# The last layer of a four-layer megakernel joined to the feed-forward, with its weights and first rows made in the feed-forward's last block

**Profiler page.** One profiled execution on the slowest core, in us unless ns is written; L12 is line 12 of the kernel. 1 busy time (PEld: TensorE's weight loads), 2 busy tenths in 40 slices (PEclk: granted clock), 3 DMA queues, 4 the chain that ended last, 5 costly groups with the idle time before them and its releaser, 6 DMA issues. The chain is left out here.

```text
span 1288.1 us, 16700 instructions
## 1 busy us (share of the span) xinstructions
PE 1170.8 (91%) x6137; PEld 715.2 (56%) x6208; DVE 715.8 (56%) x1374; ACT 583.2 (45%) x1047; POOL 338.5 (26%) x366
## 2 busy tenths in 40 slices
PE   4879999999989999999998799999999999299995
PEld 4535534543543433344535577788788787256663
DVE  4378598688678897788713643331421300655654
ACT  5425456465547677857574443211111111134443
POOL 1214114112220231211034554111211111115554
PEclk9989999999989999999999999999999999699998
DMA  4451502400140420303120222300200100500304
GB/s 157 97 83 55 94 18 42 108 17 18 29 87 1 107 34 18 75 18 67 28 99 26 73 66 87 107 22 1 98 1 1 66 1 1 150 28 5 126 0 130
DMA packets 71567, 72.15 MB, mean 56 GB/s; under 512 B 39826, under 2 KB 45226, under 8 KB 71468
## 3 DMA queue, kind: packets, MB, share of 16 engines
q1 hardware_dynamic: 67284, 60.35, 18.8%
q0 software_dynamic: 3152, 8.63, 2.1%
q10 hardware_dynamic: 1056, 2.16, 0.5%
HBM read 51.86 MB, written 18.87 MB: 55 GB/s over the span
## 5 line engine op out<-in xcount | busy, mean ns | idle before, releaser
L1125 DVE TENSOR_REDUCE mx<-bank 128x1 f32<-128x512 f32 (+2 forms) x576 | 364.6, 684 | 98.5 <-PE bank L1317 54.7
L1048 ACT ACTIVATE PT<-ST 128x512 f32<-128x512 f32 x576 | 311.4, 600 | 106.4 <-PE ST L1393 62.4
L1314 PE MATMUL bank<-KS,QS 125*128 125x512 bf16 (+2 forms) x896 | 204.1, 309 | 12.5 <-DMA QS<-q_scratch 4.2
L1393 PE MATMUL ST<-QS,KS 128*128 128x512 bf16 x527 | 185.0, 383 | 9.1 <-DMA QS<-mparts 3.3
L1407 PE MATMUL PO<-PT,V 128*32 128x512 f32 x1152 | 152.8, 604 | 1.4 <-ACT PT L1048 1.0
L1694 DVE TENSOR_TENSOR f_h<-f_h,f_pair 128x512 f32<-128x512 f32 (+1 forms) x44 | 30.2, 687 | 207.5 <-ACT f_h L1643 207.5
L1314 PEld LDWEIGHTS bank<-KS,QS 125*128 125x128 bf16 x896 | 78.5, 99 | 113.3 <-DVE mx L1125 33.5
L56 PE MATMUL f_pair<-f_xT,gw 128*128 128x512 f32 (+1 forms) x352 | 140.0, 398 | 0.0
L58 PE MATMUL f_pair<-f_xT,gw 128*128 128x512 f32 (+1 forms) x352 | 137.9, 392 | 0.0
L57 PE MATMUL f_pair<-f_xT,gw 128*128 128x512 f32 (+1 forms) x352 | 137.9, 392 | 0.0
L1643 ACT ACTIVATE f_h<-f_pair 128x512 f32<-128x512 f32 (+1 forms) x44 | 26.3, 598 | 218.9 <-PE f_pair L58 218.8
(11 more groups left out here) (208 smaller groups left out, 1806.6 us busy)
## 6 DMA issues: line engine op xcount, KB each, us to landing
QS<-q_scratch SPq DMA_DIRECT2D x96, 128.0 KB
l_x<-x_dram SPq DMA_DIRECT2D x12, 512.0 KB, 4.1
q_scratch<-QP SPq DMA_DIRECT2D x36, 128.0 KB, 1.9
xres<-_attn_hidden_states_dram POOLq DMA_DIRECT2D x16, 256.0 KB, 3.1
x_dram<-xout POOLq DMA_DIRECT2D x16, 256.0 KB, 2.4
xin<-x_dram SPq DMA_DIRECT2D x4, 1024.0 KB, 7.6
f_xsum<-x_dram SPq DMA_DIRECT2D x4, 1024.0 KB, 7.2
x_dram<-f_xsum SPq DMA_DIRECT2D x4, 1024.0 KB, 4.6
```

The costliest lines, as they stand in the source:

```text
L1048: act.activation(PT[:, quad % PT_RING, n % 4, :], ST[:, n % ST_RING, :], ACT.Exp).then_inc(p_done, 1)
L1125: v.tensor_reduce(mx[:, i % 2, z, h:h + m], at(u).rearrange("p (m k) -> p m k", m=m), AX.X, ALU.max).then_inc(bank_free_dve, 1)
L1314: last = pe.matmul(at(u)[:, j * w:(j + 1) * w], QS[0:ROWS1, slot, h + j, :], KS[b][0:ROWS1, k0:k0 + w], start=(j == 0 or not diag), stop=( ...
L1393: last = pe.matmul(dst, KS[b][0:ROWS2, kb * P:(kb + 1) * P], QS[0:ROWS2, slot, h:h + 4, :], start=True, stop=not diag)
```

**Old kernel.**

| what | before |
| --- | --- |
| median of 3 runs | 1293.03 us |
| range of the runs | 1291.48 to 1293.97 us |
| the profiled execution's own time | 1289.91 us |
| its span | 1288.1 us |
| PE, DVE, ACT, POOL busy | 91%, 56%, 45%, 26% |
| mean granted clock of TensorE | 0.977 |

**Computes.**

```python
x = x + _layernorm(_L0_attn_ref(_layernorm(x), ...))   # attention, 32 heads of 16, causal, ALiBi
x = x + _layernorm(_L0_ffn_ref(_layernorm(x), ...))    # h = silu(x @ Wg) * (x @ Wu); h @ Wd, 512 -> 1376 -> 512, 4-bit weights
x = x + _layernorm(_L1_attn_ref(_layernorm(x), mask, weight, bias))
x = x + _layernorm(_L1_ffn_ref(_layernorm(x), ...))

def _L1_attn_ref(data, mask, weight, bias):            # N = K = 512, blocks of 32 x 32
    bm = mask.reshape(Nb, BH, Kb, BW).sum(axis=(1, 3)) > 0
    wb = weight.reshape(Nb, BH, Kb, BW) * bm[:, None, :, None].astype(weight.dtype)
    return jnp.einsum('bsk,nk->bsn', data, wb.reshape(N, K)) + bias

def _L1_ffn_ref(x, W_base, b_base, enc0, enc1, coefs0, coefs1, mask0, mask1):
    base = jnp.einsum('bsd,od->bso', x, W_base) + b_base
    e0, e1 = jnp.einsum('bsd,rd->bsr', x, enc0), jnp.einsum('bsd,rd->bsr', x, enc1)
    w0, w1 = coefs0 * mask0, coefs1 * mask1
    decoded = jnp.einsum('bsr,eor->ebso', e0, w0) + jnp.einsum('bsr,eor->ebso', e1, w1)
    return base + real_fourier_orthogonal_multiply(decoded).sum(axis=0) * SCALING
```

**Modification.** The last layer's functions are called in the feed-forward's own block, so the engines don't meet between the two, and each goes on with the last layer's loop when its own part of the feed-forward is done. Its preparation is given places in the feed-forward's last block of tokens (blk == FB - 1): PE's parts ("count", "wa", "mid", "turn") take a turn in the two pairs of PSUM banks after the up-projection of tiles 1, 3, 5, 7 and 10, and "wb" follows the last down-projection. VectorE's, ScalarE's and GpSimd's parts stand beside them, and the loads go out earlier, into the space of feed-forward weights that are no longer needed. The delta and the transposed base weight are now summed in PSUM by TensorE; before, ScalarE copied one and VectorE added the other. The loop of the last layer is the same but for the bank pair it takes turns in.

```diff
+NEXT_AT = {1: ("count", 0), 3: ("wa", 0), 5: ("wa", 1), 7: ("mid", 0), NT - 1: ("turn", 0)}
+NEXT = ("count", "wa", "mid", "turn", "wb")
...
+        elif blk == FB - 1 and n in NEXT_AT:
+            turns = [NEXT_AT[n]]
...
+    events.append(("down", NT - 1))
+    return events + [("wb", 0), ("wb", 1)] if blk == FB - 1 else events
...
-            for dst, src in next_loads:
-                sp.dma_start(dst, src.rearrange("(c p) n -> p c n", p=P)).then_inc(next_in, 16)
+            nxt.load_attention(sp)
...
+                if blk == FB - 2:
+                    sp.wait_ge(turned, 4 * (FB - 1))
+                    nxt.load_small(sp)
+                if blk == FB - 1:
+                    sp.wait_ge(pair_full, blk * NT + 2)
+                    nxt.load_base(sp)
+                    sp.wait_ge(down_done, blk * NT + 2)
+                    nxt.load_bias(sp)
+                    sp.wait_ge(pair_full, blk * NT + 6)
+                    nxt.load_rows(sp)
...
+                    if (blk, n) == (FB - 1, 8):
+                        nxt.pool_begin(pool)
+                    if (blk, n) == (FB - 1, 9):
+                        nxt.pool_rows(pool)
...
+                        if (blk, n) == (FB - 1, 9):
+                            nxt.normalize_first(act)
+                    elif kind in NEXT:
+                        nxt.scalar_part(act, kind, n, banks((kind, blk, n)))
...
+                        if blk == FB - 1:
+                            nxt.vector_beside(v, n)
+                    elif kind in NEXT and kind != "wb":
+                        nxt.vector_part(v, kind, n, banks((kind, blk, n)))
...
+                if blk == FB - 1:
+                    for k in range(2):
+                        nxt.vector_part(v, "wb", k, banks(("wb", blk, k)))
...
+                    elif kind in NEXT:
+                        taken(pe, (kind, blk, n))
+                        nxt.tensor_part(pe, kind, n, banks((kind, blk, n)))
...
+            pe.wait_ge(y_ready, 4 * FB)
...
+        def read(eng, kind, n):
+            if kind == "count":
+                eng.wait_ge(on_ready, 1)
+            elif kind == "wa":
+                eng.wait_ge(wT_lo, 2 * n + 2)
+            elif kind == "mid":
+                eng.wait_ge(M_ready, 1)
+            elif kind == "turn":
+                eng.wait_ge(xtlo, 6)
+            else:
+                eng.wait_ge(wT_lo, DC + 2 * n + 2)
...
+        def load_small(sp):
             sp.dma_start(blockones[:], blockones_d).then_inc(blockones_in, 16)
-            sp.dma_start(gmask[:], gmask_d).then_inc(bias_in, 16)
+            sp.dma_start(gmask[:], gmask_d).then_inc(gmask_in, 16)
+            for dst, src in ((cm[:, :, :, 0:RA], coefs[0]), (cm[:, :, :, RA:R], coefs[1]), (ka[:], cmasks[0]), (kb[:], cmasks[1])):
+                for e in range(NE):
+                    sp.dma_start(dst[:, e], src[e].rearrange("(c p) r -> p c r", p=P)).then_inc(coefs_in, 16)
+            sp.dma_start(E[0:RA, :], enc[0]).then_inc(coefs_in, 16)
+            sp.dma_start(E[RA:R, :], enc[1]).then_inc(coefs_in, 16)
...
+        def load_base(sp):
+            sp.dma_start(fourier[:], chunks(fourier_d)).then_inc(fourier_in, 16)
+            sp.dma_start(wb[:], chunks(w_base)).then_inc(wb_in, 16)
...
+        def load_bias(sp):
             for l, b in enumerate((b_attn, b_base)):
                 sp.dma_start(braw[:, l, :], b.partition_broadcast(2)).then_inc(bias_in, 16)
-            load_x(0)
-            load_x(1)
-            for dst, src in ((ca, coefs[0]), (cb, coefs[1]), (ka, cmasks[0]), (kb, cmasks[1])):
-                sp.dma_start(dst[:].rearrange("p e c r -> p (e c) r"), src.rearrange("e (c p) r -> p (e c) r", p=P)).then_inc(coefs_in, 16)
-            sp.dma_start(E[0:RA, :], enc[0]).then_inc(coefs_in, 16)
-            sp.dma_start(E[RA:R, :], enc[1]).then_inc(coefs_in, 16)
-            sp.dma_start(fourier[:], chunks(fourier_d)).then_inc(coefs_in, 16)
-            sp.dma_start(wb[:], chunks(w_base)).then_inc(wb_in, 16)
-            load_x(2)
-            load_x(3)
...
+        def load_rows(sp):
+            for d in range(DUOS):
+                sp.dma_start(x[:, d], rows(x2_dram, d * DUO)).then_inc(x_in[d], 16)
...
+        def pool_rows(pool):
             for k in range(2):
-                scale_shift(0, 0, k, var_x, shift_x, 2 * k + 2)
...
+        def vector_beside(v, n):
+            if n == 0:
+                v.wait_ge(ahead_in, 32)
+                v.tensor_reduce(msum[:, :], mi.rearrange("p c (k w) -> p (c k) w", w=BLK), AX.X, ALU.add).then_inc(mask_ready, 1)
+            elif n == 5:
+                v.wait_ge(coefs_in, 16 * COEFS)
+                link(v, v.tensor_tensor(cm[:, :, :, 0:RA].rearrange("p e c r -> p (e c) r"), cm[:, :, :, 0:RA].rearrange("p e c r -> p (e c) r"),
+                                        ka[:].rearrange("p e c r -> p (e c) r"), ALU.mult))
+                link(v, v.tensor_tensor(cm[:, :, :, RA:R].rearrange("p e c r -> p (e c) r"), cm[:, :, :, RA:R].rearrange("p e c r -> p (e c) r"),
+                                        kb[:].rearrange("p e c r -> p (e c) r"), ALU.mult))
+                link(v, v.tensor_tensor(cm[:, 0], cm[:, 0], cm[:, 1], ALU.add))
+                v.tensor_tensor(cm[:, 0], cm[:, 0], cm[:, 2], ALU.add).then_inc(csum_ready, 1)
+            elif n == 8:
+                v.memset(ones[:, :], 1.0).then_inc(ones_set, 1)
+                v.sem_inc(xtlo, 4)
+                v.wait_ge(bias_in, 32)
+                v.wait_ge(gmask_in, 16)
+                link(v, v.tensor_copy(hi(bhi[:]), braw[:]))
+                for l in range(2):
+                    v.scalar_tensor_tensor(hi(bias[l]), bhi[:, l, :], gmask[0:2, 2:3], braw[:, l, :], ALU.mult, ALU.add).then_inc(b_ready, 1)
+            elif n == 9:
+                for k in range(2):
+                    row_moments(v, 0, k, 4 * k + 4)
...
+        def vector_part(v, kind, n, banks):
+            if kind == "count":
+                v.wait_ge(count_done, 1)
+                v.tensor_scalar(on[:, :], banks[:, 0, 0:DC * D // BLK], 0.0, None, ALU.is_gt).then_inc(on_ready, 1)
+                v.wait_ge(on_ready, 1)
+                for c in range(DC):
+                    w = wa[:, c, :].rearrange("p (k w) -> p k w", w=BLK)
+                    v.tensor_tensor(w, w, on[:, c * D // BLK:(c + 1) * D // BLK].unsqueeze(2).to_broadcast([P, D // BLK, BLK]), ALU.mult).then_inc(wm_ready, 1)
+            elif kind in ("wa", "wb"):
+                l = int(kind == "wb")
+                for c in (2 * n, 2 * n + 1):
+                    v.wait_ge(wT_hi, l * DC + c + 1)
+                    v.tensor_tensor(hi(wT[l][1][:, c, :]), banks[:, c % 2, :], wT[l][0][:, c, :], ALU.subtract).then_inc(wT_lo, 1)
+            elif kind == "mid":
+                v.wait_ge(M_done, 1)
+                v.tensor_scalar(M[:, :], banks[0:R, 0, :], SCALING, None, ALU.mult).then_inc(M_ready, 1)
+            else:
+                low_parts(v, 0, 0)
...
+        def normalize_first(act):
+            for k in range(2):
+                normalize(act, 0, k)
...
+        def scalar_part(act, kind, n, banks):
+            if kind in ("wa", "wb"):
+                l = int(kind == "wb")
+                for c in (2 * n, 2 * n + 1):
+                    act.wait_ge((a_turned, b_turned)[l], c + 1)
+                    act.activation(hi(wT[l][0][:, c, :]), banks[:, c % 2, :], ACT.Copy).then_inc(wT_hi, 1)
+            elif kind == "turn":
+                high_parts(act, 0, 0)
...
+        def tensor_part(pe, kind, n, banks):
+            if kind == "count":
+                pe.sem_inc(turned, 4)
+                pe.sem_inc(y_done, 4)
+                pe.wait_ge(blockones_in, 16)
+                pe.wait_ge(mask_ready, 1)
+                pe.matmul(banks[:, 0, 0:DC * D // BLK], blockones[:, :], msum[:, :], start=True, stop=True).then_inc(count_done, 1)
+            elif kind == "wa":
+                pe.wait_ge(wm_ready, DC)
+                for c in (2 * n, 2 * n + 1):
+                    for m in range(DC):
+                        last = pe.transpose(banks[:, c % 2, m * P:(m + 1) * P], wa[:, m, c * P:(c + 1) * P], ident[:, :])
+                    last.then_inc(a_turned, 1)
+            elif kind == "mid":
+                pe.wait_ge(csum_ready, 1)
+                pe.wait_ge(fourier_in, 16)
+                for c in range(DC):
+                    last = pe.matmul(banks[0:R, 0, :], cm[:, 0, c, :], fourier[:, c, :], start=(c == 0), stop=(c == DC - 1))
+                last.then_inc(M_done, 1)
+            elif kind == "turn":
+                transposes(pe, 0, 0)
+            else:
+                pe.wait_ge(wb_in, 16)
+                pe.wait_ge(M_ready, 1)
+                for c in (2 * n, 2 * n + 1):
+                    pe.matmul(banks[:, c % 2, :], E[:, c * P:(c + 1) * P], M[:, :], start=True, stop=False, skip_group_check=True)
+                    for m in range(DC):
```

(171 more changed lines are left out.)

151 lines of the change are left out of this document (7 added, 144 removed).

**Estimate beforehand.** TensorE was taken to bound the feed-forward and most of the last layer, starved between them. Minus 34, plus 9, minus 2.5 gave minus 27 us, or 1266 us, 8 times in 10 between 1259 and 1274 us.

**After the run.** Faster: a run takes 2.2% less time than it did.

The changed kernel takes 1264.36 us (median of 4 runs, 1261.81 to 1265.83) against 1293.5 us for the kernel before (4 runs, 1291.48 to 1294.01): a ratio of 0.9781, 95% interval 0.9764 to 0.9797, 29 us or 2.2% faster. The profiled executions took 1263.67 and 1289.91 us.

A forecast was written before the change was run, and what follows sets the result against it.

The forecast's parts named there:

- The hole shrinks from about 43 to about 9 us, minus 34 us: Between the feed-forward's last matmul and the last layer's first product: TensorE's gap shrinks to about 9 us, minus 34 us.
- the transposing matmuls: In "wb", after the last down-projection: sixteen transposing matmuls take under 3 us of its about 7 us on TensorE.
- The split on VectorE: In the remaining hole: VectorE's first split of "wb" follows it, as do eight transposes, within about 9 us.
- What remains is TensorE's own work, with the residual sum beside it: After the last down-projection: TensorE makes "wb", about 7 us, beside the residual sum that frees f_Y's banks after 5.3 us.
- 9 us move into the last block, 1 us of small waits is covered, net 8: In the feed-forward's last block: inserted preparation adds 9 us of TensorE time and covers about 1 us of small waits.
- No stall of the feed-forward by the inserted pieces: Last block: rival was in-order queues stalling 7 us at each of five pieces, about 1301 us; chance of slower 0.03.
- The clock stays at full and returns 1.5 us in the loop: First steps of the last layer's loop: with the short hole the clock should stay at full, returning another 1.5 us.

**Why the prediction was right.**

The main cause of the 29 us is that TensorE no longer stands idle between the feed-forward and the last layer: from its last down-projection to its first product of the last layer 43.1 us passed before and 9.6 us pass now. In the 43.1 us TensorE was idle for 23.9 us and busy for 19.2 us, at a mean granted clock of 0.72; in the 9.6 us it is busy throughout at 1.00, and the work moved out of them made the last block only 5.9 us longer. Most of the gain is the place of the preparation. With the preparation put back behind the feed-forward, and still no meeting, the kernel took 1285.75 us, 0.4% under the kernel before, and the hole was 38.0 us. The meeting of all engines between the two stages is the smaller share: put back alone it made the kernel 1275.44 us, 1.2% under before, with a hole of 18.6 us, because the engines then wait for the last store, which lands 4.2 us after its issue. With both put back the kernel took 1292.1 us, level with before. The two costs add up to more than both together cost: by the traces of block, hole and loop the late preparation costs 20.9 us, the meeting 10.8 us, both 27.7 us, so one wait partly covers the other.

- **The hole shrinks from about 43 to about 9 us, minus 34 us: right.** It went to 9.6 us, minus 33.5 us. The parts were those forecast: "wb", then eight transposes. "wb" took 8.5 us where 7 us were estimated. The missed term is the transposing matmuls: they were priced at under 3 us for all sixteen by groups of plain transposes, but here they add the transposed weight to the delta in PSUM and run as ordinary matmuls, 1.16 us for four and 4.6 us for sixteen. In the kernel before, a delta product and four transposes took 1.64 us from start to start; in the changed kernel the same share of "wb" takes 2.14 us, 2.0 us more over the four shares. The split on VectorE was counted as a time of its own behind "wb", and it runs beside the rest of it. That the two errors partly cancel is luck.
- **What remains is TensorE's own work, with the residual sum beside it: right.** The sum was over 3 us before "wb" was. With "wb" moved into the last block as well, the block grew by 8.6 us, the hole shrank by 2.0, TensorE waited 5.6 us for the sum, and the kernel took 1271.46 us. What is left in the hole fills a wait that has to be there.
- **9 us move into the last block, 1 us of small waits is covered, net 8: 2 us too much.** The block grew by 5.9 us. The pieces cost 7.0 us, not 9: "wa" was priced at 3.7 us from rows where the granted clock was mostly half, and took 2.1 us at the full clock; "turn", priced as half of it, took 1.0 us; "mid" was corrected for the clock to 3.5 us and took 3.6.
- **No stall of the feed-forward by the inserted pieces: right.** That was the way to a slower kernel, 7 us at each of five pieces. TensorE was busy for 96.80 of the block's 96.80 us, while VectorE's busy time rose from 15.15 to 34.81 us and ScalarE's from 13.53 to 19.48.
- **The clock stays at full and returns 1.5 us in the loop: wrong, this step failed.** The clock did stay at full through the joint, but the loop took 133.6 us against 133.9. The prediction took the granted clock of 0.83 just behind the hole as what the hole had left. It wasn't: from 1130 to 1140 us, still inside the hole, the clock was back at 1.00, and it fell anew after 1140 us:

```profile
1130.00:1140.00 10.00, 8.72 (x32) 3.44 (x30) 5.25 (x9) 4.58 (x8) 0.00 (x0) 1.00 0.00 0
```

The changed kernel has such a fall too, at 1131 us, some 17 us into its loop, behind a wait of 1.4 us. So the price of a fall, 1.5 us, was about right (the loop took 132.0 us in the one kernel whose loop has no stretch at the half clock, and 133.4 to 133.9 us in the four with one), but the shorter hole didn't remove the fall.

The sum of the terms as measured: -33.5 in the hole, +5.9 in the block, -0.3 in the loop, together -27.9 us, against -27 forecast, which was -27.5 before rounding, from -34, +8 and -1.5. The block was charged 2.1 us too much; the clock was credited with 1.2 us and the hole with 0.5 us too much. That these nearly cancel is luck. The medians differ by 29 us, 1 us more than the traces' stretches; the part of the kernel that isn't touched varied by up to 4.3 us between traces, so this last microsecond isn't explained.

**What to carry to other kernels.**

- Where TensorE bounds one stage and starves at the next one's set-up, put the set-up beside the first stage piece by piece: here 7.0 us of TensorE's work, inserted where the other engines' results were ready in time, made the block 5.9 us longer and, with the meeting gone too, the hole 33.5 us shorter, because TensorE had been idle for over half of the hole and at a low clock for much of the rest.
- Leave some set-up for the wait that cannot be removed: the 8.5 us of "wb" beside the last residual sum made the hole only 2.0 us longer than without it, and moved into the block they cost 8.6 us there, 7 us of the kernel's time.
- Price work by rows at the clock and in the form it will run at, and look for what a meeting of the engines waits for: here it was the landing of the last store, and TensorE started 0.8 us after it.

**What the runs showed of the hardware.**

- **An idle gap is paid twice.** After TensorE had stood for 5.6 to 8.0 us the first products ran at a granted clock of 0.50, that is 1.2 of 2.4 GHz, with matmuls of 0.63 us instead of 0.39. The Trainium skill says in "TensorE: Matmul & The Clock Gate", Part 1, that "the default state is throttled, and activity releases the throttle"; the traces agree: 0.50 behind the wait, 1.00 some microseconds into the loop.
- **A much shorter gap can come before a fall too.** In the changed kernel TensorE had been busy without a break since the last block began; then it was idle for 1.4 us between two steps of the loop, and within the next microsecond the clock fell (windows of 1 us, PE alone: busy us, clock):

```profile
1129.00:1130.00 1.00, 0.17 (x1) 1.00 0.00 0
1130.00:1131.00 1.00, 0.42 (x4) 1.00 0.00 0
1131.00:1132.00 1.00, 1.00 (x7) 0.71 0.00 0
1132.00:1133.00 1.00, 1.00 (x4) 0.50 0.00 0
```

In the kernel before, the same stood ahead of the loop's first product, after 1.1 us of idle time:

```profile
1138.00:1139.00 1.00, 0.56 (x2) 1.00 0.00 0
1139.00:1140.00 1.00, 0.35 (x3) 1.00 0.00 0
1140.00:1141.00 1.00, 1.00 (x8) 0.58 0.00 0
1141.00:1142.00 1.00, 1.00 (x4) 0.50 0.00 0
```

Most such gaps had no such effect. The loop of the changed kernel has seven of 1.25 to 1.41 us, and the clock fell at the first alone. The loop with the preparation late and no meeting has seven as well, 9.3 us in all, and no window below 1.00; it took 132.0 us, the shortest of the six. With the meeting put back alone the clock fell at 1207 us, and with both put back at 1243 us, each time behind a gap of 1.3 us. What decides which gap the clock falls at stays open. A fall cost 1.4 to 1.9 us of loop, going by 132.0 us against 133.4 to 133.9 us with one fall or one start at half clock; with both, the loop took 135.4 us.
- **A transposing fp32 matmul against the identity costs about twice a transpose.** "wb" does its transposes as ordinary accumulating matmuls: four take 1.16 us. In the kernel before, four transposes of the same matrix took 0.65 us, also at a granted clock of 1.00:

```profile
1132.52 1.12 PE L2134 MATMUL l_psum<-l_M,l_E 40*128 40x512 f32 x2 [0.19 <-DVE l_M L2030]
1133.58 0.65 PE L2128 MATMUL l_psum<-ident,l_wb 128*128 128x128 f32 x4
1134.16 1.12 PE L2134 MATMUL l_psum<-l_M,l_E 40*128 40x512 f32 x2
```

Eight transposes in a row of the same shape take 1.04 us in the changed kernel. The same Trainium skill page says under Terms that `transpose_mode` is "4× faster for FP32"; the traces have 0.29 us against 0.16 us each, a factor of 1.8, and against 0.13 us in the row of eight, a factor of 2.2. Summing in PSUM saves four copies on ScalarE and four sums on VectorE and costs TensorE 2.0 us in the hole (four times 2.14 instead of 1.64 us); no run took this part alone, so what it is worth in the changed kernel stays open.
